# Two fp32 products as three passes of hi and lo, and a new placement of tiles, banks and operations in a stack of four graph layers

**Trace summary.** How to read it: one execution, slowest core, us unless ns; L and a number is a source line. 1 busy time by engine, 2 the same in 40 slices (tenths; PEclk the granted TensorE clock), 3 DMA queues, 4 the chain that set the end, 5 groups by cost and what they waited for, 6 DMA issues and landing times.

```text
span 701.3 us, 15429 instructions
## 1 busy us (share of the span) xinstructions
PE 671.1 (96%) x4948; PEld 645.0 (92%) x4948; DVE 609.2 (87%) x1840; ACT 491.8 (70%) x1062; POOL 345.9 (49%) x648
## 2 busy tenths in 40 slices
PE   6788999999999999999999999999999999999975
PEld 5677999999999999999999999999999999999965
DVE  6668999999999999999999999999999999987542
ACT  4456787777777877777778787777777877776541
POOL 2325545655455456554554565545545655445220
PEclk9999999999999999999999999999999999999996
DMA  8010111110011111100111111101111100000000
GB/s 262 31 31 30 33 46 46 46 45 34 11 45 45 45 45 45 45 32 13 45 45 45 45 45 45 38 7 45 45 45 45 45 15 15 15 7 10 16 20 26
DMA packets 29030, 27.94 MB, mean 40 GB/s; under 512 B 2256, under 2 KB 28752, under 8 KB 29008
## 3 DMA queue, kind: packets, MB, share of 16 engines
q1 hardware_dynamic: 29008, 27.67, 12.2%
HBM read 19.27 MB, written 8.39 MB: 39 GB/s over the span
## 4 chain that ended last, share of the span: by engine, by line
PE 89%; DVE 1%; POOL 1%; ACT 1%; issue 0%; ACTq 0%; POOLq 0%
PE ps_l L286 36%; PE ps_l1b L297 15%; PE ps_u L286 13%; PE ps_l1b L286 12%; PE ps_ex L297 7%; PE ps_l L267 2%; PE ps_adj L267 2%; PE ps_s L310 1%; PE ps_adj L275 1%; ACT x L472 0%; POOL rstd L966 0%; POOL rstd L977 0%; DVE sup_lo L653 0%; POOL res L959 0%; DVE stats L659 0%
## 5 line engine op out<-in xcount | busy, mean ns | idle before, releaser
L959 POOL TENSOR_TENSOR res<-agg,x 128x512 f32<-128x512 f32 x32 | 51.8, 1619 | 203.7 <-ACT agg L604 203.7
L472 ACT ACTIVATE x<-res,shift,rstd 128x256 f32<-128x256 f32 x256 | 136.2, 591 | 14.8 <-POOL shift L968 11.7
L659 DVE BATCH_NORM_STATS2 stats<-res 128x6 f32<-128x256 f32 x256 | 95.7, 416 | 2.5 <-POOL res L959 1.1
L297 PE MATMUL ps_ex<-eT_full,x_in 128*128 128x256 f32 x256 | 60.5, 379 | 0.1
L297 PE MATMUL ps_l1b<-w_raw,h1T_full 128*128 128x256 f32 x256 | 60.6, 379 | 0.0
L297 PE MATMUL ps_l1b<-w_raw,h2T_full 128*128 128x256 f32 x256 | 60.5, 379 | 0.0
L952 POOL TENSOR_TENSOR x_b<-x,b_rows 128x512 f32<-128x512 f32 x32 | 45.1, 1411 | 21.7 <-ACT x L472 21.7
L803 DVE SCALAR_TENSOR_TENSOR link_terms<-adj_in,eye 128x256 f32<-128x256 f32 x64 | 55.2, 901 | 0.0
L653 DVE TENSOR_TENSOR sup_lo<-ps_l1b,sup_hi 128x512 fp32r<-128x512 f32 x64 | 44.1, 689 | 10.3 <-ACT sup_hi L467 10.3
L467 ACT ACTIVATE a1T_hi<-ps_l 128x512 fp32r<-128x512 f32 x32 | 19.1, 598 | 47.1 <-PE ps_l L286 47.1
L297 PEld LDWEIGHTS ps_ex<-eT_full,x_in 128*128 128x128 f32 x256 | 46.2, 190 | 5.2 <-issue 0.2
(11 more groups left out here) (149 smaller groups left out, 2735.1 us busy)
## 6 DMA issues: line engine op xcount, KB each, us to landing
x_in<-in_x_dram SPq DMA_DIRECT2D x32, 256.0 KB, 2.7
adj_in<-in_adj_dram SPq DMA_DIRECT2D x32, 256.0 KB, 3.0
out_dram<-x SPq DMA_DIRECT2D x32, 256.0 KB, 3.0
w_raw<-in_L_gnn_W_dram SPq DMA_DIRECT2D x3, 256.0 KB, 6.1
wc_raw<-in_L_gnn_W_dram SPq DMA_DIRECT2D x1, 512.0 KB, 5.6
w_raw<-in_L_gnn_w_dram SPq DMA_DIRECT2D x1, 256.0 KB, 2.9
wg_raw<-in_L_gnn_W_dram SPq DMA_DIRECT2D x1, 256.0 KB, 6.6
b_rows<-in_L_gnn_b_dram SPq DMA_DIRECT2D x2, 128.0 KB, 5.2
```

Of the source, the lines that this page charges most:

```text
L297: mm = pe.matmul(dst[:, rt, :], left[:, ct, rt * P:(rt + 1) * P], right[:, ct, :], start=(ct == 0), stop=(ct == NT - 1), skip_group_check= ...
L472: ins = act.activation(dst[:, rt, :], res[n][:, rt, :], ACT.Identity, bias=shift[n][:, rt:rt + 1], scale=rstd[n][:, rt:rt + 1])
L659: ins = dve.bn_stats(stats[n][:, rt, :], res[n][:, rt, :])
L959: pool.tensor_tensor(res[2][:], agg[:], x2[slot % 2][:], ALU.add).then_inc(res_ok[2], 1)
```

**Starting point.**

| | us |
|---|---|
| median of 3 runs | 704.73 (704.71 to 705.06) |
| profiled execution: time | 703.12 |
| profiled execution: span | 701.3 |
| TensorE busy | 671.1 (96%) |
| VectorE busy | 609.2 (87%) |
| ScalarE busy | 491.8 (70%) |
| GpSimd busy | 345.9 (49%) |

**Task.**

```python
# x, adj: (32, 256, 256)
# layer 0: y = x @ w; s = y @ a; A = s_i + s_j
A = jnp.tanh(A / 8.0) * 8.0
A = jnp.where(A >= 0, A, 0.1 * A)
A = jnp.exp(A) * adj
A = A / sum(A, -1) * sum(adj, -1);   r0 = A @ x @ w
# layer 1: three GCN layers
h1 = relu(adj @ (x @ W1) + b1)
h2 = relu(adj @ (h1 @ W2) + b2)
r1 = adj @ (h2 @ W3) + b3
# layer 2: norm = dinv_i * max(adj != 0, eye) * dinv_j
r2 = tanh(norm @ (x @ W) + b)
# layer 3
agg = adj @ x / max(sum(adj, -1), 1e-6)
r3 = relu(concat([x, agg], 2) @ W.T)
# after each layer: x = layernorm(x + r)
```

**Change tried.** h1T.W2 and h2T.W3 become `product` calls on hi and lo: ScalarE rounds h1T, h2T, W2 and W3, and GpSimd subtracts. A step becomes 40 slots; every engine lists its operations by a stage number counted in slots, so each has a new order, and a graph's operations span some 200 slots (five graphs in flight). Eight graphs are started ahead of the loop, which covers starts 8 to 23, and the rest is unrolled. The PSUM banks are shared along the chain (x^T.E and its product with W0 in `ps_l0`, a1T and h1T in `ps_a1`, the two hidden products in `ps_l1`, layer 3 in `ps_l3`), the pre-activation of layer 3 is written to PSUM, some tiles get a second buffer, the tiles in SBUF lie in another order, and `bn_stats` and `bn_aggr` of a norm stand together. The filler matmuls go, except for 15 at the start.

```diff
+PERIOD = 40
+LOOP = (8, 24)
...
-        gate_leaky = sb("gate_leaky", [NT, N])
+        gate = ring(2, "gate", [NT, N])
+        sb("shifts_the_next_tiles", [NT])
+        ExT, x1_parts, a1T, h1, sup2, h2, sup3, msg, a2T, x3T, z = (
+            split(n) for n in ("ExT", "x1_parts", "a1T", "h1", "sup2", "h2", "sup3", "msg", "a2T", "x3T", "z"))
+        sb("shifts_them_back", [NT])
...
+        def due(when, s, stage):
+            lag, at = divmod(stage, PERIOD)
...
+            elif at == s:
+                q, k = when
+                yield q * RING + (k - lag), (k - lag) % RING, q + (k - lag) // RING
...
         @block.tensor
...
-                    product_f32(ps_l1b, h2T_full, raws["w3"], sup3_mm)
...
-                        keep_warm(ps_adj, 14)
...
-                    product_f32(ps_l1b, h1T_full, raws["w2"], sup2_mm)
...
+                for g, k, quad in due(when, s, 42):
+                    if again(g):
+                        pe.wait_ge(res_ok[0], g)
+                    pe.wait_ge(x_loaded[k], 16 * quad + 16)
+                    pe.wait_ge(e_full, g + 1)
+                    product_f32(ps_l0, x_in[k], eT[k % 2], ExT_mm)
...
+                for g, k, quad in due(when, s, 94):
+                    if first(g):
+                        pe.wait_ge(w_lo["w2"], 1)
+                    if again(g):
+                        pe.wait_ge(res_ok[1], g)
+                    pe.wait_ge(h1_lo, g + 1)
+                    product(ps_l1, h1, W2, sup2_mm)
+
+                for g, k, quad in due(when, s, 98):
+                    pe.wait_ge(sup2_lo, g + 1)
+                    product(ps_l1, sup2, adjT[k], h2_mm)
+
+                for g, k, quad in due(when, s, 108):
+                    if first(g):
+                        pe.wait_ge(w_lo["w3"], 1)
+                    pe.wait_ge(h2_lo, g + 1)
+                    product(ps_l1, h2, W3, sup3_mm)
...
         @block.scalar
...
+                for g, k, quad in due(when, s, 60):
+                    if again(g):
+                        act.wait_ge(sup2_mm, g)
+                    act.wait_ge(h1_full, g + 1)
+                    copy(h1[0][:], h1T[:], h1_hi)
...
         @block.vector
...
-            def norm_stats(n, g):
+            def norm_mean_var(n, g):
                 dve.wait_ge(res_ok[n], g + 1)
                 for rt in range(NT):
                     ins = dve.bn_stats(stats[n][:, rt, :], res[n][:, rt, :])
                 ins.then_inc(stats_ok[n], 1)
+                dve.wait_ge(stats_ok[n], g + 1)
...
                 dve.memset(wait_pad[n][:], 0.0)
                 for rt in range(NT):
                     ins = dve.bn_aggr(mean_var[n][:, rt, :], stats[n][:, rt, :])
                 ins.then_inc(mean_var_ok[n], 1)
...
         @block.gpsimd
...
+                for g, k, quad in due(when, s, 54):
+                    pool.wait_ge(h1_hi, g + 1)
+                    rest(h1[1][:], h1T[:], h1[0][:], h1_lo)
```

More of the change, by code:

```diff
@@ L50, in split, with ring @@
             return sb(name + "_hi", [NT, width], F32R), sb(name + "_lo", [NT, width], F32R)
+        def ring(n, name, shape, dt=F32):
+            return [sb(f"{name}{k}", shape, dt) for k in range(n)]
         def sem(name):
@@ L112, in resnorm_gnn_stack @@
[L112 to L122, removed]
+        linkT = ring(RING, "linkT", [NT, N], F32R)
@@ new lines, in resnorm_gnn_stack @@
+        adjT_full = ring(2, "adjT_full", [NT, N])
+        gate = ring(2, "gate", [NT, N])
+        eT = ring(2, "eT", [NT, N])
+        unread_s, unread_rows, unread_links, unread_esum = (
+            sb(n, [NT, N]) for n in ("unread_s", "unread_rows", "unread_links", "unread_esum"))
+        h1T, h2T = sb("h1T", [NT, N]), sb("h2T", [NT, N])
+        res = ring(4, "res", [NT, F])
+        x1 = ring(2, "x1_", [NT, F])
+        x1_b3 = ring(2, "x1_b3_", [NT, F])
+        x2 = ring(2, "x2_", [NT, F])
@@ L158, in resnorm_gnn_stack @@
+        adj_lo, dinv_ok, x1_b3_ok, h1_lo, h2_lo = (sem(n) for n in ("adj_lo", "dinv_ok", "x1_b3_ok", "h1_lo", "h2_lo"))
         res_ok = [sem(f"res_ok{n}") for n in range(4)]
@@ L169, in steps @@
         def steps(eng, step):
-            for k in range(RING):
-                step(k, 0, k)
-            with eng.Fori(1, QUADS) as q:
+            for s in range(-200, 700):
+                step("opening", s)
+            with eng.Fori(LOOP[0] // RING, LOOP[1] // RING) as q:
                 for k in range(RING):
[L175 to L181, removed]
+                    for s in range(PERIOD):
+                        step((q, k), s)
@@ new lines, in steps, with start @@
+            for s in range(700, 1700):
+                step("closing", s)
+        def start(g):
+            if g < len(OPENING):
+                return OPENING[g]
+            return CLOSING[g - G] if g >= G - len(CLOSING) else g * PERIOD
+        def due(when, s, stage):
+            lag, at = divmod(stage, PERIOD)
+            if when == "opening":
+                for g in range(0, LOOP[0] - lag):
+                    if start(g) + stage == s:
+                        yield g, g % RING, g // RING
+            elif when == "closing":
+                for g in range(LOOP[1] - lag, G):
+                    if start(g) + stage == s:
+                        yield g, g % RING, g // RING
+            elif at == s:
+                q, k = when
+                yield q * RING + (k - lag), (k - lag) % RING, q + (k - lag) // RING
@@ L183, in first, with again, load @@
+        def again(g, ring=1):
+            return not isinstance(g, int) or g >= ring
         def first(g):
             return isinstance(g, int) and g == 0
-        def last(g):
-            return isinstance(g, int) and g == G - 1
         @block.sync
         def _(sp):
[L194 to L202, removed]
+            x_g = x.rearrange("(q k) (t p) f -> q k p t f", k=RING, p=P)
+            adj_g = adj.rearrange("(q k) (t p) f -> q k p t f", k=RING, p=P)
+            out_g = out.rearrange("(q k) (t p) f -> q k p t f", k=RING, p=P)
+            def load(quad, k):
+                sp.dma_start(x_in[k][:], x_g[quad, k]).then_inc(x_loaded[k], 16)
+                sp.dma_start(adj_in[k][:], adj_g[quad, k]).then_inc(adj_loaded[k], 16)
@@ L230, in _, with step @@
             load(0, 3)
[L232 to L245, removed]
-            for k in range(RING):
[L248 to L258, removed]
+            weight("w3", raws["w3"][:], w3)
+            weight("wg", raws["wg"][:], wg)
+            weight("wc", wc_raw[:], wc)
+            def step(when, s):
+                for g, k, quad in due(when, s, -152):
+                    if not again(g, 4):
+                        continue
+                    sp.wait_ge(adjT_mm, g - 3)
+                    sp.wait_ge(rowsum_ok, g - 3)
+                    sp.wait_ge(links_ok, g - 3)
+                    sp.wait_ge(res_ok[0], g - 3)
+                    load(quad, k)
+                for g, k, quad in due(when, s, 140):
+                    sp.wait_ge(x4_ok, g + 1)
+                    sp.dma_start(out_g[quad, k], x4[k][:]).then_inc(stored[k], 16)
+            steps(sp, step)
+            for k in range(RING):
+                sp.wait_ge(stored[k], 16 * (G // RING) + 1)
         @block.tensor
@@ new lines, in step @@
+                    pe.wait_ge(h1_lo, g + 1)
[8 more added lines that the diff above has]
+                    product(ps_l1, h2, W3, sup3_mm)
+                for g, k, quad in due(when, s, 120):
+                    pe.wait_ge(sup3_lo, g + 1)
+                    product(ps_l1, adjT[k], sup3, o3_mm)
@@ new lines, in step @@
+                for g, k, quad in due(when, s, 135):
+                    if again(g):
+                        pe.wait_ge(agg_scaled, g)
+                    pe.wait_ge(msg_lo, g + 1)
+                    pe.wait_ge(link_ok, g + 1)
+                    product(ps_l2, msg, (linkT[k],), a2T_mm)
+                for g, k, quad in due(when, s, 140):
+                    if first(g):
+                        pe.wait_ge(w_lo["wg"], 1)
+                    pe.wait_ge(a2T_lo, g + 1)
+                    product(ps_l2, a2T, WG, agg_mm)
@@ L447, in step @@
-                if live(t - 3):
-                    g, slot = t - 3, (k - 3) % RING
-                    pe.wait_ge(a2T_lo, g + 1)
-                    if first(g):
-                        pe.wait_ge(w_lo["wg"], 1)
-                    product(ps_l2, a2T, WG, agg_mm)
+                    if again(g):
+                        pe.wait_ge(v_ok, g)
+                    pe.wait_ge(x3_ok, g + 1)
+                    turn(ps_l3, x3[k % 2], x3T_mm)
+                for g, k, quad in due(when, s, 170):
+                    pe.wait_ge(x3T_lo, g + 1)
+                    product(ps_l3, x3T, WN, z_mm)
@@ L455, in _ @@
+                for g, k, quad in due(when, s, 179):
+                    if again(g):
+                        pe.wait_ge(res_ok[3], g)
+                    pe.wait_ge(x3T_lo, g + 1)
+                    product(ps_u, x3T, WS, u_mm)
```

(255 more changed lines are left out.)

712 lines of the change are left out of this document (168 added, 544 removed).

**Outcome.** Change in run time: -0.55%.

The changed kernel takes 701.15 us (median of 6 runs, 699.45 to 703.37) against 704.72 us before: a ratio of 0.9945, 95% interval 0.9928 to 0.9962. It is faster by about 0.5%, a quarter of what was forecast. The execution that was profiled took 703.37 us, the slowest of the six.

The account below looks back on a forecast made before the run. TensorE was taken to bound the middle of the run at 20.0 us per graph. The sum was 704.7 - 16 (shorter graphs) + 1 (ends) = about 690 us, range 677 to 709, with a chance of 0.73 for faster.

Parts of the forecast that it names:

- TensorE sets the pace: Mid-run, 200 to 600 us: TensorE busy all the time, 20.0 us per graph, VectorE close behind at 18.7 us.
- The swap saves 0.6 us per graph: On TensorE, two fp32 products at 1.72 us become three passes at 1.42 us: 19.4 us per graph instead of 20.0.
- I expect the new order to lose about 0.1 us per graph there, so 16 us of the gain remain: On VectorE, slack for waits shrinks from 1.3 to 0.7 us per graph; 16 of 19 to 20 us stay gained.
- The ends: Nothing shortens by itself; without the drain's 94 fillers more runs at the lower clock, 0 to 5 us, 1 in the sum.
- The strongest way to slower: Waits chain through four in-order engines, VectorE needs 20.3 us per graph (+10), drain +5: about 720 us; slower 0.22.

**Why the forecast was right in direction and four times too large.**

**What decided the time.** The swap of two fp32 products for three passes of hi and lo makes the kernel faster: with the two products put back to fp32, and all else as changed, it took 711.33 us, 0.73% more than before the change, where the whole change is 0.55% below. So the swap is worth about 9 us, and the rest of the change (the new order above all, and the missing fillers) costs about 5 of them. What is left, some 4 us, is what was measured. This holds in the new order; the swap alone in the old order wasn't run, nor were the new banks and the new order one without the other.

**TensorE sets the pace: right before the change, and no longer quite after it.** It was busy for all 400 us between 200 and 600 us, before and after. Before, each product started right behind the one ahead; after, up to three of its starts in each period are late.

**The swap saves 0.6 us per graph: right in kind, too high.** The sum was 1.72 us for an fp32 product against 1.42 for twelve matmuls, twice. With the swap undone the mean period was 20.29 us, with it 19.83: about 0.45 us.

**"I expect the new order to lose about 0.1 us per graph there, so 16 us of the gain remain": this step failed.** It put the loss on VectorE's small slack and at 0.1 us. The loss was on TensorE, and about 0.4 us: with 0.6 us saved the period should have been 19.4 us, and it was 19.83. Without the swap the rest of the change made the mean period 20.29 us instead of 20.02. The whole change shortened it by 0.2 us instead of 0.5, which over the 31 distances between 32 graphs is about 6 us and not 16. VectorE's busy time was no limit: it fell from 374.85 to 352.20 us of 400, mostly because one operation on adjacency tiles went from 0.97 to 0.42 us in the mean. What counted was when single answers of VectorE came.

**Where TensorE loses it.** In each period of the changed kernel it waits three times for an answer that comes back just too late. Behind the last fp32 product it waits about 0.27 us (1.80 us to the next product instead of 1.54) for VectorE's subtraction x3T_lo, the lo part of layer 3's transposed input. Before the change x3T_lo was done 0.46 us before its product started; the new order put less work of TensorE between the transposes and that product (2.01 us instead of 2.42), and ScalarE answers later (x3T_lo after 2.21 us instead of 1.96). Behind the transposes of the adjacency it waits about 0.13 us for another subtraction of VectorE (0.48 us to the next product, where 0.35 is enough when the answer is there, as with the two products put back), and ahead of x3's transposes about 0.09 us for ScalarE's norm. Together that is about 0.5 us, a little of which is hidden again, since the first matmul behind a wait costs less than the one right behind an fp32 product (0.22 us instead of 0.30).

Taking single waits away did not shorten the period. When the product behind the fp32 product was made to start on x3T_hi alone, that wait was gone (1.54 us instead of 1.80) and the mean period stayed at 19.83 us: the next product then waited for GpSimd's subtraction of h1T, one of the two that the swap itself had added (1.3 us, behind a norm on the same engine). When that subtraction was moved to VectorE too, the mean period was 19.87 us: now VectorE, with one more operation ahead of it, gave the operand of layer 2 too late, and its product started 0.30 us behind the matmul ahead instead of 0.12 in 17 of 20 periods. So a product that becomes shorter, or a wait that is removed, was answered by a wait elsewhere; that the answers of three engines with in-order queues set the period together is the reading that fits, not one that a run has shown. No run had all three waits of the changed kernel gone without giving VectorE more to do, and whether the period would then fall to 19.4 us is open.

**The ends: the reason was right, the size above what the sum used.** The forecast gave 0 to 5 us to the missing fillers and put 1 us net into the sum. With fillers put back at both ends the kernel took 697.49 us, about 5 us less than the change; in two other pairs of kernels the fillers were worth about 3. The shorter periods gave about 6 us and the kernel gained 4, so the two ends together were some 2 us longer than before, where the sum had 1. The granted clock in the three last stretches was 0.91, 0.83 and 0.63 without them and 1.00, 1.00 and 0.89 with them, and one product of the last graph took 2.72 us against 1.50. From 684 to 692 us the granted clock of the changed kernel was 0.50, the lower of the two levels (1.2 and 2.4 GHz), after TensorE had stood idle for 5.43 us; a matmul took 0.21 us there, where with the fillers it took 0.12. The Trainium skill, "TensorE: Matmul & The Clock Gate", section "What's actually happening", says that the throttled state is the default and activity releases it; the trace agrees (in the last stretch 0.63 without fillers in the waits, 0.89 with them).

**The strongest way to slower did not come.** It let VectorE need 20.3 us per graph; it needed 17.5 (352.20 us in 400, at 19.83 us per graph).

**What to carry to other kernels.**

Where an engine is busy for the whole of a stretch, a shorter instruction is worth its own time only as long as no answer from another engine comes due in the time saved, and a new order can use up that margin by itself: ahead of a forecast, measure for each product how long before its start its operands were ready, and count at most that much. An engine that looks fully busy because its instructions overlap can still wait; the distance of two starts shows it, the busy share doesn't. A wait that is removed by giving its work to another engine can come back as a wait for that engine. Filler matmuls in the waits of the drain were worth 3 to 5 us here even though the drain is bound by a chain, since the chain's own products ran at the clock that they kept.

**What the runs showed that was not expected.**

The VectorE operation that compares `adj_in` with zero and joins it with `eye` lasted 971 ns in the mean before and 421 ns after, with the same operands, shapes and count (40 in 400 us). The mean hides two durations: of the two in each graph, before the change, the first took 0.42 us and the second 1.51 to 1.52, in all 20 graphs between 200 and 600 us. While the second ran, GpSimd was adding two tiles. The lines are from the timelines of VectorE and GpSimd in the kernel before:

```profile
397.19 0.42 DVE L803 SCALAR_TENSOR_TENSOR link_terms<-adj_in,eye 128x256 f32<-128x256 f32 x1
397.53 1.52 DVE L803 SCALAR_TENSOR_TENSOR link_terms<-adj_in,eye 128x256 f32<-128x256 f32 x1
397.37 1.41 POOL L952 TENSOR_TENSOR x_b<-x,b_rows 128x512 f32<-128x512 f32 x1 [0.74 <-ACT x L472]
```

In the changed kernel no GpSimd operation runs beside any of the 40, and all take 0.42 us. So the new order, which took the two engines' operations apart, fits as the cause: VectorE's operation lasted 1.10 us longer where GpSimd's ran beside it for 1.25 us. No run moved one of the two alone, so that the place of the tiles has no part in it isn't shown. What it freed was time of an engine that had slack.
